# Row sums of adj as a 129th column of L0's sum, in a four-layer graph network on eight cores

### What is the reference?

```python
h = max(layernorm(x), 0); x = x + relu(concat(h, (adj / (adj.sum(-1) + 1e-8)) @ h) @ W0 + bias)   # L0
h = max(layernorm(x), 0); x = x + gated(h)                                                        # L1
#   five times: agg = (adj != 0).T @ (h @ Wl); h = GRU(agg, h)
h = max(layernorm(x), 0); x = x + softplus(xn @ W_self + (L @ xn) @ W_neigh)                      # L2
#   xn = layernorm(h) * gamma + beta; L = I - adj scaled by its row and column sums (** -0.5)
h = max(layernorm(x), 0); x = x + relu(((1 + eps) * h + adj @ h) @ W1 + b1) @ W2 + b2             # L3
```

### What was edited?

L0's neighbours get a tile of 129 columns for each graph, the last of them ones. The matmul with adj then gives the sum and, in column 129, the row sums of adj; `add_rows` goes. Four times 129 columns do not fit a bank, so the fourth graph of each group has a bank of its own (`l0_last`), and `sum_rows`, `gather` and `close0` read two banks. ScalarE writes the neighbours, and L2 reads them, with a stride of 129. Bank homes are dealt anew, and the orders of all engines are new: among others, VectorE now calls `constants` after `statistics0(0)`, TensorE has 15 fillers in place of 18 after the first five and two more after `l0_products(0)`, `column_sums` and `late_weights` of VectorE come later, `finish` 0 to 4 of VectorE and `add_b2` 0 to 4 of GpSimd stand at the very end. SyncE's order of loads is the same, and only some turns of L1 swap.

```diff
+SUMMED = P + 1
+SUM_FIRST, SUM_LAST = [group[:-1] for group in GROUPS], [group[-1:] for group in GROUPS]
...
-               l0_sum="I Q H T".split(),
-               message_n="I I T I J I J T J T X I J I X T I T I T".split(),
...
-               fold="J X X J X".split(),
-               add_rows="Q Z H I".split())
...
+               l0_sum="X J X I".split(),
+               message_n="R X X J I J T J J I X I J T I X I X T X".split(),
...
+               fold="Z T X J X".split(),
+               l0_last="H X J T".split())
...
+def of_neigh(neigh, part):
+    return neigh[:, bass.ds(part[0], len(part)), 0:P]
...
+def summed(bank, part):
+    return bank[:, 0:len(part) * SUMMED].rearrange("p (b d) -> p b d", d=SUMMED)
...
-        rows, rowsT, neigh, own = (sb(n, [P, NG * W]) for n in "rows rowsT neigh own".split())
+        rows, rowsT, own = (sb(n, [P, NG * W]) for n in "rows rowsT own".split())
+        neigh = sb("neigh", [P, GRAPHS, SUMMED])
...
             def constants():
                 nc.vector.memset(filler[:], 1.0).then_inc(filler_set, 1)
-                nc.vector.memset(ones[:], 1.0)
+                nc.vector.memset(neigh[:, :, P], 1.0)
                 nc.vector.memset(ones_row[:], 1.0).then_inc(ones_set, 1)
                 nc.vector.memset(minus_half[:], -0.5).then_inc(half_set, 1)
...
             def sum_rows(g):
-                here, ps = at(row_inv, GROUPS[g]), bank_of["add_rows"][g]
-                dve.wait_ge(rows_added, g + 1)
-                nc.vector.tensor_scalar(here, ps[:, 0:GB], ROW_EPS, None, ALU.add).then_inc(row_safe, 1)
-                nc.vector.tensor_copy(at(sums, GROUPS[g]), ps[:, 0:GB]).then_inc(row_summed, 1)
+                parts = ((SUM_FIRST[g], bank_of["l0_sum"][g]), (SUM_LAST[g], bank_of["l0_last"][g]))
+                dve.wait_ge(l0_summed, g + 1)
+                dve.wait_ge(l0_last_summed, g + 1)
+                for part, ps in parts:
+                    last = nc.vector.tensor_scalar(at(row_inv, part), summed(ps, part)[:, :, P], ROW_EPS, None, ALU.add)
+                last.then_inc(row_safe, 1)
+                for part, ps in parts:
+                    last = nc.vector.tensor_copy(at(sums, part), summed(ps, part)[:, :, P])
+                last.then_inc(row_summed, 1)
 
             def invert_rows(g):
                 here = at(row_inv, GROUPS[g])
@@ -393,16 +409,18 @@
             def gather(g):
                 dve.wait_ge(l0_biased, g + 1)
                 dve.wait_ge(row_inv_done, g + 1)
-                dve.wait_ge(l0_summed, g + 1)
-                for b in GROUPS[g]:
-                    here = seat(bank_of["l0_sum"][g], b)
-                    last = nc.vector.scalar_tensor_tensor(here, here, row_inv[:, b:b + 1], of(own, b), ALU.mult, ALU.add)
+                for part, ps in ((SUM_FIRST[g], bank_of["l0_sum"][g]), (SUM_LAST[g], bank_of["l0_last"][g])):
+                    for n, b in enumerate(part):
+                        here = summed(ps, part)[:, n, 0:P]
+                        last = nc.vector.scalar_tensor_tensor(here, here, row_inv[:, b:b + 1], of(own, b), ALU.mult, ALU.add)
                 last.then_inc(l0_gathered, 1)
 
             def close0(g):
                 dve.wait_ge(l0_gathered, g + 1)
-                nc.vector.scalar_tensor_tensor(across(x, GROUPS[g]), bank_of["l0_sum"][g][:], 0.0, across(x, GROUPS[g]), ALU.max, ALU.add)\
-                  .then_inc(x1_done, 1)
+                for part, ps in ((SUM_FIRST[g], bank_of["l0_sum"][g]), (SUM_LAST[g], bank_of["l0_last"][g])):
+                    here = graphs(across(x, part))
+                    last = nc.vector.scalar_tensor_tensor(here, summed(ps, part)[:, :, 0:P], 0.0, here, ALU.max, ALU.add)
+                last.then_inc(x1_done, 1)
...
-            constants(); statistics0(0); variance0(0); extreme_of_fold(); extreme_of_hh(); statistics0(1); variance0(1)
-            peak_of_row(); bound_of_folds(); peak_of_all(); scales(); scales_bounded(); scales_inverted(); statistics0(2)
-            scales_set(); variance0(2); sum_rows(0); scales_last(); invert_rows(0); statistics0(3); variance0(3)
-            gather(0); scale_mask(); close0(0); statistics1(0); sum_rows(1); invert_rows(1); variance1(0); split_low(0)
-            split_low(1); gather(1); close0(1); statistics1(1); nonzero(0); variance1(1); sum_rows(2); sum_rows(3)
-            column_sums(0); column_sums(1); column_sums(2); column_sums(3); invert_rows(2); invert_rows(3)
...
-            statistics3(2); variance3(2); close2(3); finish(0); statistics3(3); hidden1(1); variance3(3); close2(4)
-            statistics3(4); variance3(4); finish(1); hidden1(2); hidden1(3); hidden1(4); finish(2); finish(3); finish(4)
+            statistics0(0); constants(); variance0(0); extreme_of_fold(); extreme_of_hh(); statistics0(1); variance0(1)
+            peak_of_row(); bound_of_folds(); peak_of_all(); statistics0(2); scales(); scales_bounded(); variance0(2)
+            scales_inverted(); scales_set(); scales_last(); statistics0(3); sum_rows(0); invert_rows(0); variance0(3)
+            gather(0); close0(0); statistics1(0); variance1(0); split_low(0); split_low(1); split_low(2); sum_rows(1)
+            invert_rows(1); gather(1); close0(1); statistics1(1); variance1(1); nonzero(0); nonzero(1); nonzero(2)
+            sum_rows(2); nonzero(3); aggregate_low(0); invert_rows(2); gather(2); close0(2); reset(0); candidate(0)
+            statistics1(2); take_new(0); variance1(2); update(0); sum_rows(3); aggregate_low(1); invert_rows(3)
+            split_low(3); gather(3); close0(3); reset(1); candidate(1); statistics1(3); aggregate_low(2); variance1(3)
...
+            statistics2(4); clip(4); statistics_of_rows(4); variance2(4); keep_lapT(3); close2(2); statistics3(2)
+            variance3(2); hidden1(1); close2(3); statistics3(3); variance3(3); close2(4); statistics3(4); variance3(4)
+            hidden1(2); hidden1(3); hidden1(4); finish(0); finish(1); finish(2); finish(3); finish(4)
...
-                nc.scalar.activation(across(neigh, GROUPS[g]), bank_of["l0_products"][g][:], ACT.Copy).then_inc(l0_neigh_done, 1)
+                nc.scalar.activation(of_neigh(neigh, GROUPS[g]), graphs(bank_of["l0_products"][g][:]), ACT.Copy).then_inc(l0_neigh_done, 1)
...
-            def add_rows(g):
-
-                ps = bank_of["add_rows"][g]
+            def sum_and_count(ps, part):
+
+                for n, b in enumerate(part):
+                    last = nc.tensor.matmul(summed(ps, part)[:, n, :], of(adjT, b), neigh[:, b, :], start=True, stop=True)
+                return last
+
+            def l0_sum(g):
+                ps = bank_of["l0_sum"][g]
                 if g == 0:
                     pe.wait_ge(ones_set, 1)
                 pe.wait_ge(adjT_loaded[g], 16)
-                take(ps, row_summed, g + 1)
-                for n, b in enumerate(GROUPS[g]):
-                    last = nc.tensor.matmul(ps[:, n:n + 1], of(adjT, b), ones[:], start=True, stop=True)
-                last.then_inc(rows_added, 1)
-
-            def l0_sum(g):
-                ps = bank_of["l0_sum"][g]
+                take(ps, x1_done, g + 1)
+                pe.wait_ge(l0_neigh_done, g + 1)
+                sum_and_count(ps, SUM_FIRST[g]).then_inc(l0_summed, 1)
+
+            def l0_last(g):
+                ps = bank_of["l0_last"][g]
                 pe.wait_ge(adjT_loaded[g], 16)
                 take(ps, x1_done, g + 1)
                 pe.wait_ge(l0_neigh_done, g + 1)
-                per_graph(ps, adjT, lambda b: of(neigh, b), GROUPS[g]).then_inc(l0_summed, 1)
+                sum_and_count(ps, SUM_LAST[g]).then_inc(l0_last_summed, 1)
...
-            start_fillers(); warm("T", 18); fold(0); fold(1); l0_turn(0); row_of_extremes(); l0_owns(0); spread_peak()
-            l0_products(0); add_rows(0); l0_turn(1); l0_sum(0); l0_owns(1); l0_products(1); l0_turn(2); add_rows(1)
-            l0_sum(1); l0_owns(2); l0_products(2); add_rows(2); l0_turn(3); add_rows(3); transposes(0); l0_products(3)
-            aggregate(0); l0_sum(2); l0_owns(3); state_r(0); message_r(0); transposes(1); state_h(0); state_z(0)
...
+            start_fillers(); warm("T", 15); fold(0); fold(1); l0_turn(0); row_of_extremes(); l0_owns(0); spread_peak()
+            l0_products(0); warm("I", 2); l0_turn(1); l0_last(0); l0_sum(0); l0_owns(1); l0_products(1); l0_turn(2)
+            l0_sum(1); l0_last(1); l0_owns(2); l0_turn(3); l0_products(2); transposes(0); l0_products(3); l0_owns(3)
+            l0_last(2); l0_sum(2); aggregate(0); state_r(0); state_h(0); state_z(0); message_r(0); transposes(1)
+            message_z(0); message_n(0); l0_sum(3); fold(2); fold(3); l0_last(3); aggregate(1); state_z(1); state_h(1)
...
+            state_low(18); keep(16); keep(17); scale_adj(3); state_low(19); root2(1); keep(18); root3(0); keep(19)
+            root2(2); add_loops(1); add_loops(2); add_loops(3); root3(1); root2(3); root2(4); root3(2); root3(3); root3(4)
```

(140 more changed lines are left out.)

37 lines of the change are left out of this document (4 added, 33 removed).

### What does the profiler show before the change?

One profiled execution on the slowest core, in us unless ns is written; L12 is line 12 of the kernel. 1 busy time (PEld: TensorE's weight loads), 2 busy tenths in 40 slices (PEclk: granted clock), 3 DMA queues, 4 the chain that ended last, 5 costly groups with the idle time before them and its releaser, 6 DMA issues.

```text
span 167.7 us, 3169 instructions; the slowest of 8 cores (163.5 to 167.7 us)
## 1 busy us (share of the span) xinstructions
PE 157.1 (94%) x1024; PEld 103.7 (62%) x1024; DVE 131.2 (78%) x424; ACT 122.2 (73%) x219; POOL 100.0 (60%) x107
## 2 busy tenths in 40 slices
PE   7869999989899989999999999999999998999992
PEld 2339999755354545555545445545664687989992
DVE  1284689988978796887697789998999999967422
ACT  3316689977989877778676868659979996787630
POOL 1216356659485895999964996757624831578200
PEclk9996599999999999999999999999999999999999
DMA  2899800000403303323414204131111000001103
GB/s 63 209 181 332 295 8 0 0 2 0 67 0 63 65 4 63 63 60 67 67 36 90 45 21 103 22 65 31 31 38 31 0 4 2 0 0 66 63 0 125
DMA packets 20591, 9.97 MB, mean 59 GB/s; under 512 B 17888, under 2 KB 18400, under 8 KB 20576
## 3 DMA queue, kind: packets, MB, share of 16 engines
q1 hardware_dynamic: 20576, 9.78, 24.3%
HBM read 4.54 MB, written 1.05 MB: 33 GB/s over the span
## 4 chain that ended last, share of the span: by engine, by line
PE 46%; DVE 15%; ACT 11%; issue 4%; DMA 2%; SPq 1%; POOL 1%; DVEq 0%
PE ps_Z L881 3%; PE ps_Z L883 3%; PE ps_Z L882 3%; PE ps_R L881 3%; PE ps_R L883 3%; PE ps_R L882 3%; DVE rgate L483 3%; ACT hid L721 2%; DMA node_lo<-state_lo 2%; PE ps_H L881 2%; PE ps_Q L901 2%; PE ps_H L882 2%; PE ps_H L883 2%; DVE ps_I L496 2%; DVE ps_I L490 2%
## 5 line engine op out<-in xcount | busy, mean ns | idle before, releaser
L274 POOL TENSOR_TENSOR norm_rstd<-norm_var,minus_half 128x4 f32<-128x4 f32 (+1 forms) x18 | 17.5, 971 | 29.7 <-DVE norm_var L360 19.8
L300 POOL TENSOR_TENSOR state_lo<-state,state_hi 128x512 f16<-128x512 f32 x20 | 23.2, 1159 | 12.5 <-ACT state_hi L694 12.0
L305 POOL TENSOR_TENSOR kept<-zgate,state 128x512 f32<-128x512 f32 x20 | 25.5, 1280 | 5.0 <-ACT zgate L709 4.8
L646 ACT ACTIVATE rows<-x,norm_shift,norm_rstd 128x128 f32<-128x128 f32 x48 | 19.8, 487 | 5.4 <-POOL norm_shift L277 5.4
L483 DVE SCALAR_TENSOR_TENSOR rgate<-ps_H,bhn,rgate 128x512 f32<-128x512 f32 x20 | 14.9, 746 | 5.9 <-ACT rgate L703 5.6
L709 ACT ACTIVATE zgate<-ps_Z,brz,gscale 128x512 f32<-128x512 f32 x20 | 15.5, 776 | 4.9 <-PE ps_Z L883 4.5
L703 ACT ACTIVATE rgate<-ps_R,brz,gscale 128x512 f32<-128x512 f32 x20 | 15.4, 771 | 4.4 <-PE ps_R L883 4.2
L477 DVE TENSOR_TENSOR agg_lo<-ps_Q,agg_hi 128x512 f16<-128x512 f32 x20 | 13.6, 682 | 2.3 <-ACT agg_hi L698 2.3
L694 ACT ACTIVATE state_hi<-state 128x512 f16<-128x512 f32 x16 | 10.0, 628 | 4.3 <-DVE state L502 4.3
L698 ACT ACTIVATE agg_hi<-ps_Q 128x512 f16<-128x512 f32 x20 | 11.9, 595 | 1.7 <-PE ps_Q L902 1.5
L350 DVE BATCH_NORM_STATS2 norm_stats<-x 128x6 f32<-128x128 f32 x48 | 10.5, 279 | 3.3 <-DMA x<-x_in 3.1
(11 more groups left out here) (314 smaller groups left out, 470.0 us busy)
## 6 DMA issues: line engine op xcount, KB each, us to landing
x<-x_in SPq DMA_DIRECT2D x4, 256.0 KB, 6.9
adjT<-adjT_in SPq DMA_DIRECT2D x4, 256.0 KB, 8.4
adj<-adj_in SPq DMA_DIRECT2D x4, 256.0 KB, 8.0
out<-hid SPq DMA_DIRECT2D x3, 256.0 KB, 2.5
fold_pack<-fold_in SPq DMA_DIRECT2D x1, 512.0 KB, 5.0
late_pack<-late_in SPq DMA_DIRECT2D x1, 448.0 KB, 9.6
node_hi<-state_hi SPq DMA_TRANSPOSE x16, 2.5
node_lo<-state_lo SPq DMA_TRANSPOSE x16, 2.5
```

The lines of the kernel that those rows point to most:

```text
L274: nc.gpsimd.tensor_tensor(at(n.rstd, part), at(n.var, part), at(minus_half, part), ALU.pow)\
L300: nc.gpsimd.tensor_tensor(state_lo[g][:], state[g][:], state_hi[g][:], ALU.subtract).then_inc(state_ready, 1)
L305: nc.gpsimd.tensor_tensor(kept[g][:], zgate[g][:], state[g][:], ALU.mult).then_inc(kept_done, 1)
L646: last = nc.scalar.activation(of(rows, b), of(x, b), ACT.Relu, bias=n.shift[:, b:b + 1], scale=n.rstd[:, b:b + 1])
```

### What were the times without the change?

| | before |
|---|---|
| median of 3 runs | 171.76 us (171.32 to 171.9) |
| the profiled execution, its own time | 169.62 us |
| its span on core 3, the slowest | 167.7 us (cores 163.5 to 167.7) |
| busy on that core: TensorE, VectorE, ScalarE, GpSimd | 157.1, 131.2, 122.2, 100.0 us |

### What did the forecast say?

The start was taken as bound by loads, then TensorE, with VectorE nearly as full: 171.76 + 4.1 (late loads) - 1.6 (gain of the rest) = 174.3 us, range 171.9 to 176.2 us.

### Faster or slower?

The kernel now needs 2.6% more time.

The changed kernel takes 173.65 us, the median of 4 runs (173.17 to 175.36), beside 171.54 us for the kernel before (169.64 to 171.9, 4 runs). The ratio is 1.0265, with a 95% interval of 1.0208 to 1.0321: slower.

A forecast was written before the change was run, and what follows sets the result against it.

The forecast's parts named there:

- the direction: Whole kernel: slower by over 0.3%, chance 0.83; within 0.3%, 0.08; faster by over 0.3%, 0.09.
- Nothing absorbs the late start: Start of L0: nearly all of 4.1 us reaches the end; the opposite case, late loads absorbed, gave 171.2 us.
- The size of the delay: Start: filler tile set at 4.97 instead of 0.84 us, moving fillers and all loads behind the first by 4.1 us.
- Only the loads were priced: Start: the tile delays loads behind the first; the matmul on L0's weight waits, ready at about 16.5 us, not 12.39.
- The gain of the rest: L0 beyond the late start: 1.6 us gained from removed TensorE stages, VectorE's added instructions and its later column sums.
- 3.2 us of TensorE's adding up: L0 on TensorE: four adding-up stages of 0.81 us each are removed, 3.2 us in all.
- twelve small instructions of VectorE: L0 on VectorE: two more reads and one closing operation per group, 0.15 us each, cost about 1.8 us over four groups.
- the tail: End of kernel: bias adding and finishes moved there cost zero, since the last projection still sets the tail.

### Why the direction was right and two sizes less so

**The main cause.** The changed kernel is slower because VectorE sets the tile for TensorE's fillers only after the statistics of the first x, and SyncE's loads wait for five fillers. The first held-back load is issued at 7.55 us in place of 3.40 us. With that one call put back in its old place the kernel took 168.78 us (ratio to the kernel before 0.9949) in place of 173.65 us (1.0265), and the same call moved in the kernel before made that one 3.35% slower. Late loads alone, with the fillers early, gave 1.0237. In the profile of the changed kernel the chain of waits begins on all eight cores with the first x, its statistics and the filler tile.

**Nothing absorbs the late start: right.** The prediction had nearly all of the delay on the path to the end. In the profiles the kernel with the late constants is behind by 4.5 us at the first matmul on L0's weight, and the changed kernel with them early by none (16.1, 11.6 and 11.2 us, means over the cores).

**The size of the delay: 4.1 us forecast, about 5 us measured.** The step that was mis-sized is that everything moves by just the time by which the tile is later. The changed kernel with and without it differ by 173.65 - 168.78 = 4.9 us, or 5.4 us by the ratios, and the kernel before lost 5.7 us. The interval of the last is wide, 3.8 to 7.6 us, so the times alone do not exclude 4.1 us; the profiles show where more comes in. Between the two forms of the changed kernel the first held-back load moves by 4.2 us, about as forecast, the first matmul on L0's weight by 4.9 us, the first reset gate by 5.2 us and the end by 4.8 us (means over the cores). So 0.7 us is added between the issue of the loads and the weight: on four cores of the changed kernel the matmul on it starts only at 16.93 to 17.46 us, on the other four at 14.48 to 15.50 us.

Those four cores then also fell below the full clock, to 0.50 in the worst stretch, and a stage of L0 took 2.08 us in place of 1.16 us on one. They have spans of 170.1 to 173.6 us, the other four 167.4 to 167.7 us, and the slowest core is the metric. Of the 4.0 us between the means of these two groups 2.1 us are there already at the weight; that the rest is the clock is argued and not isolated. Nor are such dips new: three cores of the kernel before and two of the changed kernel with early constants had them.

In other executions a late first x adds to this, as all loads of that core now follow it: to 10.18 us on one core of the kernel before with late constants. In the profile of the changed kernel the first x was in use at 3.83 to 3.94 us on all cores, so it played no part there.

**Only the loads were priced, and of them L0's weight was taken for the one waited for: incomplete.** In the profile of the changed kernel the chain of waits runs through that load on three cores, through the second x on two, through the fold's on two, and through the 20 fillers on one. The fillers stand ahead of the first fold in TensorE's order, so late fillers hold the fold back too: with the loads issued in time again and 20 late fillers the kernel took 172.1 us (1.0141), and 169.9 us (1.0002) without the last 15 of them. The Trainium skill, in "TensorE: Matmul & The Clock Gate", section "The mechanism", says that matmuls start and end strictly in program order; this trace agrees, with the fold's load read by VectorE at 7.50 us and the fold at 12.43 us, behind the fillers. In the changed kernel itself the two delays lie side by side: its fold starts 0.3 us after VectorE's read of the load (means over the cores), so missing the second cost the forecast little.

**The gain of the rest: 1.6 us forecast, about 0.9 us measured** (0.5% of 170.15 us; the interval, 0.1 to 1.6 us, just reaches the forecast). The forecast credited 3.2 us of TensorE's adding up, and charged twelve small instructions of VectorE at 0.15 us each, 1.8 us. Both terms miss. The gain does not come where TensorE lost its work: from the first matmul on L0's weight to the first reset gate it is 19.9 us before and 20.4 us with the change and early constants (means over all cores; over cores 4 to 7, where the kernel before kept its full clock, 19.1 and 20.0 us). VectorE's column sums have left that stretch too. In the kernel before they ended just where the chain of waits takes up VectorE's next instruction, the inversion of the row sums at 28.91 us (core 5; a row of its timeline, then one of its chain):

```profile
26.47 2.45 DVE L515 TENSOR_REDUCE sums<-adjT 128x4 f32<-128x512 f32 x4
...
28.91 0.15 DVE row_inv L391 x2
```

Afterwards the chain of waits of the changed kernel runs through VectorE, GpSimd and ScalarE from the joining at 25.91 us to the end of the low half of the first state at 36.0 us (`node_low`, `state_low`), and with early constants it holds no matmul from 15.92 to 32 us (core 5), so TensorE is not what is waited for. And the small instructions are cheaper than charged, as they overlap: two of 0.15 us start 0.07 us apart (20.20 and 20.27 us), which makes twelve of them about 0.8 us, an estimate.

The gain lies between the first and the 7th reset gate (32.9 to 30.8 us), and 0.6 and 0.5 us of it go again up to the 20th gate and in the tail. The column alone, in the old orders and with banks of my choice, made the kernel 2.1% slower (173.61 us). So the removed work does not pay by itself; which of the new orders and banks brings the gain, no run has separated, and neither has any run isolated the tail, which I had put at zero.

**The number fits better than its parts, by luck.** A delay forecast about 1 us too small and a gain forecast 0.7 us too large make the ratio larger than forecast: 1.0265 (1.0208 to 1.0321) against 174.3 / 171.76 = 1.015, which lies outside the interval. The time of 173.65 us comes within 0.7 us of the 174.3 us forecast only because the forecast started from a median of 171.76 us, and by the ratio the kernel before stands at 173.65 / 1.0265 = 169.2 us.

### What carries over to other kernels?

Before an instruction that signals another engine is moved behind one that waits, follow its semaphore to the end: here a memset of 0.17 us released fillers, the fillers released every load, and a swap of two calls cost 3%. Look too at what stands in the same queue behind the engine that now starts late. And less work on the busiest engine is no gain until the waits in its stretch show that it was waited for.

### What did the runs show of the hardware?

The granted clock of TensorE falls late and is paid later than the idle time that goes before it: core 0 of the changed kernel was idle from about 13.2 to 17.46 us and had 0.80 from 16 to 20 us and 0.50 (1.2 GHz) from 20 to 24 us, when it was busy throughout. The Trainium skill, in "TensorE: Matmul & The Clock Gate", section "What's actually happening", says that the clock is one of two levels and set by recent activity; the trace agrees, with 2.08 us against 1.16 us for the same eight matmuls on two cores. So a late load can cost a core more than its lateness. But the length of the wait alone does not tell it: cores whose TensorE waited 1.85 to 4.21 us for the weight fell below the full clock afterwards (in the changed kernel and with its constants first), while with early loads and 15 of 20 fillers removed a core that waited 2.64 us, like all eight, kept 1.00 from 4 to 24 us.

The landing of the first load differs between cores of one execution by over 3 us (statistics start at 3.80 us on one core and at 7.37 us on another, in the kernel before; at 3.83 to 3.94 us in the changed kernel's profile), so a chain that begins with it spreads this to all that hangs on it.
